# A loop of seven rounds written out as 224 single steps in a shifted-window attention block

## The diff under test

The loop and its two bounds are taken out. Every one of the 272 steps is emitted once per engine, in the same order and with the same instructions of work. A band's index is now always a Python integer, so every count that a wait compares with, and every image index of a DMA, is a constant, and no engine jumps back.

```diff
@@ def build
     NB = images * BANDS
-    FIRST = 9
-    rounds = (NB - FIRST - LOAD) // (TURNS * BANDS)

@@ def steps(engine, step):
-            for t in range(-LOAD, FIRST):
-                step(Band(None, t))
-            with engine.Fori(0, rounds) as i:
-                for t in range(TURNS * BANDS):
-                    step(Band(i, FIRST + t))
-            for t in range(FIRST + TURNS * BANDS * rounds, NB - STORE[1]):
+            for t in range(-LOAD, NB - STORE[1]):
                 step(Band(None, t))
```

## The computation

```python
f = jnp.roll(_ln(x.transpose(0, 2, 3, 1), g1, b1), (-3, -3), axis=(1, 2))
win = _window_partition(f)                       # 7x7 windows, 49 tokens
qkv = (win @ w_qkv + b_qkv).reshape(-1, 49, 3, 12, 8).transpose(2, 0, 3, 1, 4)
q, k, v = qkv[0], qkv[1], qkv[2]
attn = jnp.einsum('bhid,bhjd->bhij', q, k) * hd ** -0.5   # + mask of the shift
attn = softmax(attn)
out = jnp.einsum('bhij,bhjd->bihd', attn, v).reshape(-1, 49, 96) @ w_proj + b_proj
f = x + roll(_window_reverse(out), (3, 3)).transpose(0, 3, 1, 2)
m = _ln(f.transpose(0, 2, 3, 1), g2, b2)
m = gelu(m @ w_fc1 + b_fc1) @ w_fc2 + b_fc2
return f + m.transpose(0, 3, 1, 2)
```

## Baseline

| what | value |
| --- | --- |
| median of 3 runs | 2974.03 us (2972.49 to 2977.97) |
| profiled execution: time, span | 2974.94 us, 2973.1 us |
| mean granted TensorE clock | 0.990 of full speed |
| TensorE (PE) busy | 2851.0 us, 96% |
| TensorE weight loads (PEld) busy | 2383.1 us, 80% |
| VectorE (DVE) busy | 2405.7 us, 81% |
| ScalarE (ACT) busy | 2036.8 us, 69% |
| GpSimd (POOL) busy | 1760.3 us, 59% |
| chain that ended last, by engine | PE 89%, ACT 5%, issue 3%, DVE 2% |
| instructions in the trace | 141485 |
| instruction queues q8 and q14 | 7.52 MB and 2.09 MB |

### Its profile

One profiled execution on the slowest core, in us unless ns is written; L12 is line 12 of the kernel. 1 busy time (PEld: TensorE's weight loads), 2 busy tenths in 40 slices (PEclk: granted clock), 3 DMA queues, 4 the chain that ended last, 5 costly groups with the idle time before them and its releaser, 6 DMA issues.

```text
span 2973.1 us, 141485 instructions
## 1 busy us (share of the span) xinstructions
PE 2851.0 (96%) x54820; PEld 2383.1 (80%) x54820; DVE 2405.7 (81%) x7142; ACT 2036.8 (69%) x3208; POOL 1760.3 (59%) x2088
## 2 busy tenths in 40 slices
PE   3899999999999999999999999999999999999998
PEld 2788888888878888888887888888888788888886
DVE  6788887888888888788887888888888888888885
ACT  1677776677667777667766776767777677777674
POOL 3566566556656556565665566566565566666655
PEclk7999999999999999999999999999999999999999
DMA  3444444444445444444444444444444444444441
GB/s 72 126 123 126 130 121 126 121 125 126 126 118 130 125 129 123 120 125 123 125 129 114 124 127 125 125 123 125 130 122 126 121 124 130 127 121 129 122 113 42
DMA packets 414934, 359.65 MB, mean 121 GB/s; under 512 B 63646, under 2 KB 414176, under 8 KB 414204
## 3 DMA queue, kind: packets, MB, share of 16 engines
q1 hardware_dynamic: 414220, 350.04, 45.1%
HBM read 193.29 MB, written 154.14 MB: 117 GB/s over the span
## 4 chain that ended last, share of the span: by engine, by line
PE 89%; ACT 5%; issue 3%; DVE 2%; SPq 0%; DMA 0%; POOL 0%; DVEq 0%; POOLq 0%; ACTq 0%
PE psum L502 18%; PE psum L484 10%; PE psum L417 8%; PE psum L466 8%; PE psum L528 7%; PE psum L543 6%; PE psum L618 5%; PE psum L619 5%; PE psum L591 5%; PE psum L424 5%; ACT probs L678 4%; PE psum L428 3%; PE psum L581 3%; PE psum L445 2%; PE psum L570 1%
## 5 line engine op out<-in xcount | busy, mean ns | idle before, releaser
L678 ACT ACTIVATE probs<-psum 113x784 f32<-113x784 f32 x768 | 633.0, 824 | 639.1 <-PE psum L484 635.8
L796 DVE TENSOR_REDUCE nmax<-psum 113x16 f32<-113x784 f32 x768 | 745.5, 971 | 152.0 <-PE psum L466 151.6
L380 POOL TENSOR_SCALAR ve<-mv 98x8 f32<-98x8 f32 (+1 forms) x264 | 64.1, 243 | 1118.7 <-DVE mv L825 1085.9
L502 PE MATMUL psum<-vbd,probs 128*49 128x18 f32 x24576 | 642.5, 198 | 3.7 <-issue 3.0
L502 PEld LDWEIGHTS psum<-vbd,probs 128*49 128x49 f32 x24576 | 632.5, 126 | 6.7 <-issue 6.1
L387 POOL TENSOR_TENSOR rs<-ve,half 98x8 f32<-98x8 f32 (+1 forms) x264 | 435.3, 1649 | 0.0
L484 PE MATMUL psum<-qbd,kst 128*49 128x196 f16 x6144 | 401.5, 251 | 32.9 <-DVE xfl L831 21.9
L392 POOL TENSOR_TENSOR xn<-xn,rs 98x768 f32<-98x768 f32 (+1 forms) x264 | 383.3, 1452 | 74.5 <-POOL rs L387 74.5
L820 DVE BATCH_NORM_STATS2 st<-tok 98x6 f32<-98x96 f32 x2080 | 359.5, 246 | 71.3 <-ACT tok L685 56.4
L466 PE MATMUL psum<-kbd,qst 128*49 128x196 f16 x6144 | 399.2, 250 | 10.6 <-DMA kbd<-stack_pages 7.1
L383 POOL TENSOR_TENSOR xn<-tok,mv 98x768 f32<-98x768 f32 (+1 forms) x264 | 384.8, 1458 | 0.6 <-POOL ve L380 0.6
(11 more groups left out here) (90 smaller groups left out, 5716.3 us busy)
## 6 DMA issues: line engine op xcount, KB each, us to landing
stack_pages<-nat SPq DMA_DIRECT2D x256, 294.0 KB, 3.0
kst<-stack_pages SPq DMA_DIRECT2D x256, 220.5 KB
qbd<-stack_pages SPq DMA_DIRECT2D x1024, 55.1 KB
stack_pages<-nat SPq DMA_DIRECT2D x256, 147.0 KB, 2.1
xr<-in_x_dram SPq DMA_DIRECT2D x224, 147.0 KB, 3.2
out_dram<-yr SPq DMA_DIRECT2D x224, 147.0 KB, 2.3
qst<-stack_pages SPq DMA_DIRECT2D x256, 73.5 KB
kbd<-stack_pages SPq DMA_DIRECT2D x1024, 18.4 KB
```

The costliest lines, as they stand in the source:

```text
L502: last = nc.tensor.matmul(dst[:, :, h, :], probs[:, b.c % 2, h // 4, p, h % 4 * L:(h % 4 + 1) * L], vbd[:, b.c % 4, p * NH + h, :, :], sta ...
L678: nc.scalar.activation(probs[0:PR, b.c % 2, u, :, :].rearrange("j (g q) k -> j g (q k)", g=2), psum[0:PR, B:B + 2, 0:2 * CH], ACT.Exp).the ...
L796: nc.vector.tensor_reduce(dst, psum[0:PR, A:A + 2, 0:2 * CH].rearrange("i g (q h j) -> i g q h j", q=2, j=L), axis=AX.X, op=ALU.max, negat ...
```

## Timing with the edit

About level: a run takes 0.26% less time than it did.

The changed kernel takes 2967.99 us (median of 9 runs, 2964.62 to 2972.67); the kernel before, run beside it, 2976.73 us (9 runs, 2972.43 to 2982.64). The ratio is 0.9974, with a 95% interval of 0.9963 to 0.9986: faster by a quarter of a per cent, where the prediction said 2950 us. The profiled execution after took 2970.1 us, its span is 2967.9 us, 5.2 us under the 2973.1 us of the span before, and the mean granted TensorE clock went from 0.990 to 0.996.

The account below looks back on a forecast made before the run. The prediction took TensorE to bound the loop. From 2974 us it took off 32 us above the steady pace and added 8 us for slips, giving 2950 us, with a range of 2938 to 2968 us.

Parts of the forecast that it names:

- Waits that compare with a register cost TensorE nothing: TensorE's steady loop: register arithmetic gets no price, as pairs of steps written out with constants run no faster than 22.2 us.
- The six jumps back stop VectorE, and TensorE waits for it, 15.6 us: Loop's jumps back: VectorE lacks instructions, 4.0 us at the first; TensorE waits on its subtraction 6 times, 15.6 us in all.
- All 32 us above the pace belong to the jumps: Steps 12 to 236: 32 us above pace, 15.6 in waits, the rest lower clock and catching up; nearly all should go.
- the lower clock: TensorE right after the six waits: a lower granted clock, with engines catching up, makes the rest of 32 us beyond 15.6.
- 8 us are left for slips of written-out code: Whole written-out kernel: 8 us kept for slips like the two late pairs 1.2 us over the pace each.
- strongest way to the other side: Written-out code slipping throughout: 27 us of new stalls over 224 steps, 2996 us if twice as dense; slower by over 0.2%: 0.06.
- two slow pairs near the end: Two pairs of steps in code with no loop, near the end, each 1.2 us over the pace.
- the first 28 steps of the first round: Straight code within the loop's body, running clean; taken as evidence against slips all along written-out code.
- The sum: Whole kernel: 2974 us less 32 us gained plus 8 us for slips gives 2950 us.

## Afterwards

### Why the prediction was wrong

The main cause of the measured outcome: the written-out kernel loses at the ends of TensorE's instruction blocks nearly what it gains at the jumps. TensorE's program is fetched in blocks of 256 instructions (16384 bytes a packet of its instruction queue), and in the changed kernel 47 of 386 blocks came late, 26.7 us in all. Between steps 12 and 236 the kernel before was 32.0 us above its clean pace of 22.22 us a pair of steps, and the changed kernel is 28.1 us above it. With 13 single register instructions added to a pair, which keep the ends of blocks at seven places, and 120 semaphore increments ahead of the first step, the same written-out code is 0.8 us above the pace and the kernel takes 2955.9 us. With 41 of those increments left out, which moves every end by 41 instructions, it is 23.8 us above the pace and takes 2973.8 us.

- **Waits that compare with a register cost TensorE nothing.** Right. A clean pair takes 22.22 us with registers and with constants.
- **The six jumps back stop VectorE, and TensorE waits for it, 15.6 us.** Right in kind and number. After the change VectorE's six stops of 20.3 us in all are gone, and so are TensorE's six waits. What the prediction did not see is that TensorE's own jump, hidden behind VectorE's, costs as much: with TensorE alone looped the kernel took 2973.81 us, no different from before (ratio 0.999, 0.9978 to 1.0001). And with all but TensorE looped it took 2989.13 us, 21 us over the changed kernel: that is what the jumps of the other engines cost.
- **All 32 us above the pace belong to the jumps.** Slightly too much. The six pairs of steps in which a jump lies hold 24.4 us. Of these 15.6 us are the waits, and the lower clock that the prediction gave as the rest is there: right behind three of the six waits, in which TensorE had stood for 3.2, 2.7 and 3.1 us, the granted clock was 0.79 (522 to 530 us), 0.79 (1242 to 1250 us), and 0.70 and then 0.88 (1600 to 1612 and to 1624 us), part of the time at 1.2 and not 2.4 GHz. By these rows it cost about 8.4 us, an estimate. The other 106 pairs held 7.6 us, of which 4.3 us are 11 delays at block ends: the loop had them as well.
- **8 us are left for slips of written-out code.** This is the step that failed. The changed kernel stayed 28.1 us above the pace, 26.7 us of it in 47 delays at ends of blocks. The prediction had the right figure in hand, as its strongest way to the other side: two slow pairs near the end, 27 us if spread over all steps. It set that aside because the first 28 steps of the first round were clean. But those steps had 894 or 895 instructions a pair, which keeps the ends of blocks in nearly the same places; written out with constants a pair has 883, and the ends wander. A clean stretch of the loop's body was evidence for that body's places only. The two slow pairs, in the part behind the loop with its 883 instructions a pair, were such slips: in each a block ends, 213 and 354 instructions behind an even projection, and the next instruction comes 1.1 us late.
- **The sum.** 32 gained and 8 lost gives 24 us; the spans give 32.0 - 28.1 = 3.9 us in these steps and 1.3 us around them, 5.2 us; the medians differ by 8.7 us. The time lies just at the upper end of the range, and the gain is about a third of the 24 us forecast. That the total still fell within the range is not to the credit of the sum, whose second term was 20 us too small.

What stays open: what starts a fetch. In the changed kernel it began 2.2 to 3.3 us ahead of nearly all the late instructions and up to 8.8 us ahead of others. In the kernel with 41 increments left out, the same end of a block was late in 34 of 56 cases, those in which the fetch began 96 to 148 instructions ahead, and not in the 22 in which it began 182 to 244 ahead. No run changed the start of a fetch by itself.

### What to carry to other kernels

A jump back stopped VectorE for 2.8 to 4.0 us and TensorE, in the kernel with TensorE alone looped, for 1.7 to 2.6 us. The most loaded engine pays for its own or its partner's, so taking away one of the two gained nothing here (2973.8 and 2989.1 us, against 2977.6 us of the kernel before, run beside them). Before writing out a loop on an engine that issues short instructions in bursts, count its instructions a turn against the block of its instruction queue's packets: if a turn is not near a whole or half number of blocks, block ends wander through the bursts. Keeping them in place is not enough, as the places decide: 0.8 or 23.8 us here, 41 instructions apart. If such slips show ("issue" in the midst of equal instructions, at numbers with one remainder), move the ends with single cheap instructions placed between long ones. Several in a row cost 1.9 us a pair of steps here, and 120 ahead of the first step 17 us.

### What the runs showed of the hardware

- TensorE can run out of instructions without any jump: in the changed kernel 47 delays of 0.3 to 1.3 us, every one at the same remainder by 256. In 45 of them it goes on 1.2 to 1.6 us after the packet of its instruction queue (q8) has ended, and 2.2 to 3.3 us after that packet began.
- A fetch began 87 to 297 instructions ahead of its block in the changed kernel. At one and the same block end of the padded kernel with the 41 increments left out, the block was late when its fetch began 96 to 148 instructions ahead, and in time at 182 to 244.
- A semaphore increment in TensorE's program takes 0.15 us of its sequencer: 13 in a row cost 1.9 us a pair of steps and, with 115 ahead of the first step, 235 us in all (3202.83 - 2967.99), while 13 single register instructions a pair, between matmuls that start 0.17 us apart or more, cost nothing that shows (0.8 us over the pace in 112 pairs).
- The loop's register instructions worked as padding: with them a pair had 894 or 895 instructions, near 3.5 blocks, and without them 883.
